# Eight picked tables, an unrolled order of work and a ring of row units in a DLRM kernel

**Profiler page.** How to read it: one execution, slowest core, us unless ns; L and a number is a source line. 1 busy time by engine, 2 the same in 40 slices (tenths; PEclk the granted TensorE clock), 3 DMA queues, 4 the chain that set the end, 5 groups by cost and what they waited for, 6 DMA issues and landing times.

```text
span 575.7 us, 8279 instructions
## 1 busy us (share of the span) xinstructions
PE 406.1 (71%) x2808; PEld 366.2 (64%) x2808; DVE 145.0 (25%) x324; ACT 207.6 (36%) x359; POOL 297.6 (52%) x308
## 2 busy tenths in 40 slices
PE   0031577875497759877679869876679769898797
PEld 0031477764397647776479757775579657797686
DVE  0011763510243005410244005410234005400100
ACT  0022252434034423443225423443225423476333
POOL 6775655656563665667355655667435665600000
PEclk9985787965787998998778888998769888999799
DMA  5544414142521415251421515251422415103520
GB/s 98 144 158 141 135 48 100 42 75 71 139 57 34 95 47 136 53 108 47 96 71 42 94 46 134 53 108 46 100 64 47 97 41 135 50 9 74 116 46 14
DMA packets 61692, 46.19 MB, mean 80 GB/s; under 512 B 41956, under 2 KB 55317, under 8 KB 61674
## 3 DMA queue, kind: packets, MB, share of 16 engines
q0 software_dynamic: 9728, 19.94, 16.8%
q1 hardware_dynamic: 50734, 24.21, 16.4%
q10 hardware_dynamic: 1212, 1.79, 1.1%
HBM read 38.55 MB, written 7.36 MB: 80 GB/s over the span
## 4 chain that ended last, share of the span: by engine, by line
PE 59%; issue 14%; another core or an unknown queue 13%; SPq 8%; DMA 2%; ACT 2%; DVE 2%; ACTq 0%
PE turn_ps L503 22%; PE gram_ps L483 16%; PE mlp_ps L537 13%; PE unit_ps L465 6%; SPq L372 4%; DVE one_hot L738 1%; DMA picked_ids_sb<-picked_ids 1%; PE turn_ps L567 1%; SPq L281 1%; PE gram_ps L567 1%; SPq L301 1%; SPq L313 1%; ACT gram L631 1%; DMA gram_scratch<-gram 1%
## 5 line engine op out<-in xcount | busy, mean ns | idle before, releaser
L414 POOL DMA_INDIRECT rows<-tbl,index x304 | 297.4, 978 | 206.9 <-issue 81.7
L503 PE MATMUL turn_ps<-one_hot,halves 125*128 125x256 f32 x928 | 172.5, 331 | 80.3 <-DVE one_hot L738 37.4
L738 DVE TENSOR_SCALAR one_hot<-picked_ids_sb,row_sb 125x512 fp32r<-125x512 int32 (+1 forms) x272 | 119.7, 467 | 342.8 <-PE turn_ps L503 162.7
L503 PEld LDWEIGHTS turn_ps<-one_hot,halves 125*128 125x128 f32 x928 | 143.2, 224 | 96.7 <-issue 56.9
L483 PE MATMUL gram_ps<-emb 128*108 128x108 f32 x1024 | 130.1, 275 | 19.1 <-issue 14.4
L483 PEld LDWEIGHTS gram_ps<-emb 128*108 128x108 f32 x1024 | 122.6, 190 | 23.8 <-issue 16.3
L620 ACT COPY emb<-unit_ps 128x512 f32<-128x512 f32 (+1 forms) x80 | 86.3, 1081 | 83.1 <-remote 48.3
L631 ACT COPY gram<-gram_ps 108x432 f32<-108x432 f32 x112 | 60.0, 538 | 143.5 <-remote 75.4
L465 PE MATMUL unit_ps<-eye_sb,rows 128*128 128x128 f32 x304 | 53.5, 301 | 25.1 <-DMA eye_sb<-eye 24.5
L537 PE MATMUL mlp_ps<-h,w_sb 128*128 128x256 f32 (+1 forms) x140 | 44.0, 434 | 33.6 <-ACT h L663 30.5
L465 PEld LDWEIGHTS unit_ps<-eye_sb,rows 128*128 128x128 f32 x304 | 41.2, 156 | 30.7 <-DMA eye_sb<-eye 24.5
(11 more groups left out here) (28 smaller groups left out, 69.2 us busy)
## 6 DMA issues: line engine op xcount, KB each, us to landing
picked_ids_sb<-picked_ids SPq DMA_DIRECT2D x24, 250.0 KB
gram_scratch<-gram SPq DMA_DIRECT2D x28, 182.2 KB
rows<-tbl,index POOLq DMA_INDIRECT x304
emb<-tbl SPq DMA_DIRECT2D x6, 500.0 KB
pairs<-gram_scratch SPq DMA_DIRECT2D x21, 117.0 KB
gram_scratch<-gram SPq DMA_DIRECT2D x28, 42.2 KB
x_tile<-x_t SPq DMA_DIRECT2D x16, 64.0 KB
picked_ids_sb<-picked_ids SPq DMA_DIRECT2D x8, 125.0 KB
```

What stands on the lines that cost most here:

```text
L414: nc.gpsimd.indirect_dma_start(out=rows[:, i, PLACE[f] - 1, :], out_offset=None, in_=tables[f], in_offset=bass.IndirectOffsetOnAxis(ap=ind ...
L503: last = nc.tensor.matmul(turn_ps[turn % 2][:, a * CHUNK:(a + 1) * CHUNK], halves[:, half, at:at + DIM], one_hot[:, n % RING, a * CHUNK:(a ...
L738: nc.vector.tensor_scalar(one_hot[:, n % RING, 0:(n1 - n0) * CHUNK], picked_ids_sb[:, n0:n1, :].rearrange("p a m -> p (a m)"), row_sb[:, k ...
```

**Starting point.**

| what | value |
|---|---|
| timed, median of 3 runs | 443.25 us (441.39 to 443.51) |
| span of the profiled execution | 575.7 us |
| TensorE matmul busy | 406.1 us (71%), 2808 instructions |
| GpSimd busy | 297.6 us (52%), 308 instructions |
| ScalarE busy | 207.6 us (36%) |
| VectorE busy | 145.0 us (25%) |
| DMA | 46.19 MB, 304 row gathers |

**Computes.**

```python
e = jnp.stack([tbl_0[ids[:, 0]], ..., tbl_25[ids[:, 25]]], axis=1)   # (2048, 26, 128)
combined = jnp.concatenate([dense[:, None, :], e], axis=1)           # (2048, 27, 128)
inter = jnp.einsum('bfd,bgd->bfg', combined, combined)[:, IU0, IU1]  # 351 pairs
h = jnp.concatenate([dense, inter, dense], axis=1)                   # 607 columns
h = jnp.maximum(h @ W_top1 + b_top1, 0.0)                            # 512
h = jnp.maximum(h @ W_top2 + b_top2, 0.0)                            # 256
y = h @ W_top3                                                       # 1
```

**Patch.** An eighth table (table 1, 1250 rows) is picked instead of gathered: 18 gathers per tile, and the last turn picks two tables in place of one. The loops are unrolled, and a static list is made by `schedule()`. The picked indices get two buffers. The tables are loaded, cast and split turn by turn, each turn followed by its picks. The row buffers become a ring of five units, one tile in all (before: ten). The embeddings have three tile slots in place of four, and the member index moves innermost, so that a copy writes runs of four values (16 bytes). The last two tiles go through the same split MLP as the chunks, tile by tile. Results are stored as whole rows, and the host puts them back in order.

```diff
-TURNS = [([8, 9], 8), ([10, 13], 8), ([19, 21], 8), ([0], 10)]
+TURNS = [([8, 9], 8), ([10, 13], 8), ([19, 21], 8), ([0, 1], 10)]
...
+UNIT_SIZES = [4, 4, 4, 3, 3]
+ROW_SLOTS = 5
+EMB_SLOTS = 3
+ODD_PICKS, SECOND_PICKS = 5, 20
...
+def filler(t):
+    gram = [("gram", t - 1, b) for b in range(GRAM_BATCHES)]
+    if t % 2:
+        c = (t + 1) // 2
+        first = ODD_PICKS if t > 1 else SECOND_PICKS
+        picks = [("pick", c, n) for n in range(first)] if c < CHUNKS else []
+        mlp = [("mlp", (t - 3) // 2, m) for m in MLP_ITEMS] if t > 1 else []
+        if t == TILES - 1:
+            return gram + mlp + [("mlp", LAST_Q, m) for m in MLP_ITEMS]
+        return picks[:2] + gram + merge(mlp, picks[2:])
+    c = t // 2
+    first = ODD_PICKS if t > 2 else SECOND_PICKS
+    return gram + [("pick", c, n) for n in range(first, PICKS)]
...
+def schedule():
+    out = []
+    for u in range(NU):
+        if u < NT:
+            out += [("table", n) for n in turn_tables(u)]
+        out.append(("unit", 0, u))
+        if u < NT:
+            out += [("pick", 0, n) for n in range(PICK_END[u - 1] if u else 0, PICK_END[u])]
+    for t in range(1, TILES):
+        items = filler(t)
+        total = sum(columns(x) for x in items)
+        done, u = 0, 0
+        for x in items:
+            out.append(x)
+            done += columns(x)
+            while u < NU - 1 and done * UNIT_END[-1] >= total * UNIT_END[u]:
+                out.append(("unit", t, u))
+                u += 1
+        out += [("unit", t, v) for v in range(u, NU)]
+    out += [("gram", TILES - 1, b) for b in range(GRAM_BATCHES)]
+    out += [("mlp", LAST_Q + 1, m) for m in MLP_ITEMS]
+    return out
...
-        rows = sb("rows", [P, 2, len(GATHERED), DIM])
-        emb = sb("emb", [P, LAP_TILES, GROUPS, MEMBERS, FEATURES])
-        picked_ids_sb = sb("picked_ids_sb", [PART_ROWS, len(PICKED), CHUNK], I32)
+        rows = sb("rows", [P, ROW_SLOTS, 4, DIM])
+        emb = sb("emb", [P, EMB_SLOTS, GROUPS, FEATURES, MEMBERS])
+        ids_sb = sb("ids_sb", [P, 2, len(PICKED), CHUNK], I32)
...
+            def load_ids(c, turn):
+                if c >= 2 and turn == 0:
+                    sp.wait_ge(one_hot_ready, PICKS * (c - 1))
...
+            for turn in range(NT):
+                for n in turn_tables(turn):
+                    load_table(n)
+                load_ids(0, turn)
...
+            for t in range(TILES):
+                if t < 2:
+                    pool.wait_ge(index_in[t], 16)
+                for u, unit in enumerate(UNITS):
+                    n = NU * t + u
+                    if n >= ROW_SLOTS:
+                        pool.wait_ge(unit_ready, n - ROW_SLOTS + 1)
+                    for a, f in enumerate(unit):
+                        nc.gpsimd.indirect_dma_start(
+                            out=rows[:, n % ROW_SLOTS, a, :], out_offset=None, in_=tables[f],
...
+            build_one_hots(1)
+            for c in range(2, CHUNKS):
+                split_pairs(c - 2)
+                build_one_hots(c)
+            for q in range(CHUNKS - 2, len(SPANS)):
+                split_pairs(q)
```

More of the change, by code:

```diff
@@ L24 @@
 CHUNKS = BATCH // CHUNK
[L25 to L27 removed]
+MEMBERS = 4
+GROUPS = TILE // MEMBERS
 CHUNK_GROUPS = GROUPS * CHUNK_TILES
@@ L51 @@
 PART_KINDS = sorted(set(PARTS_OF.values()))
-RING = 3
 PART_AT = {f: sum(PARTS_OF[g] for g in PICKED[:n]) for n, f in enumerate(PICKED)}
 ALL_PARTS = sum(PARTS_OF[f] for f in PICKED)
+RING = 3
+UNIT_SIZES = [4, 4, 4, 3, 3]
+NU = len(UNIT_SIZES)
+UNIT_END = [sum(UNIT_SIZES[:u + 1]) for u in range(NU)]
+UNITS = [GATHERED[UNIT_END[u] - UNIT_SIZES[u]:UNIT_END[u]] for u in range(NU)]
+ROW_SLOTS = 5
+PLACE = {f: 1 + n for n, f in enumerate(GATHERED + PICKED)}
+EMB_SLOTS = 3
 SHIFTS = (FEATURES - 1) // 2
@@ L68 @@
 MLP_ITEMS = [(acc, k) for acc in range(ACCS) for k in range(LAST_K[acc] + 1)]
[L76 to L85, removed]
+SPANS = [(c * CHUNK, CHUNK) for c in range(CHUNKS - 1)] + [((TILES - 2 + j) * TILE, TILE) for j in range(2)]
+LAST_Q = len(SPANS) - 2
+SCRATCH_DMAS = 2 * MEMBERS
+ODD_PICKS, SECOND_PICKS = 5, 20
 def merge(*lists):
@@ L91, in merge @@
     return [v for _, _, v in sorted(keyed, key=lambda k: k[:2])]
[L94 to L110, removed]
@@ L113, in steps @@
[L113 to L135, removed]
@@ L138, in build, with turn_tables, columns @@
-def build(nc, ids, picked_ids, x_t, tables, w_pairs, w_dense_a, w_dense_b, b1, w2, b2, w3, eye, row_of, out):
-    ids_t = ids.rearrange("(t p) f -> t p f", p=P)
+def turn_tables(turn):
+    n0 = PICKED.index(TURNS[turn][0][0])
+    return range(n0, n0 + len(TURNS[turn][0]))
+def columns(event):
+    kind, which = event[0], event[1:]
+    if kind == "gram":
+        return 4 * BATCH_GROUPS * GROUP_COLS
+    if kind == "pick":
+        return 2 * len(TURNS[PICK_ITEMS[which[1]][0]][0]) * CHUNK
+    q, (acc, k) = which
+    return (3 if acc < H1_TILES and k > 0 else 4) * SPANS[q][1]
@@ L205, in build @@
[L205 to L217, removed]
+        hidden = sb("hidden", [P, H1_TILES + H2_TILES, CHUNK])
+        h1, h2 = hidden[:, 0:H1_TILES], hidden[:, H1_TILES:]
+        y_row = h1[0:1, 0, :]
@@ new lines, in build @@
+        gram_flat = gram[:].rearrange("r s g q -> r (s g q)")
+        tile_cols = MEMBERS * FEATURES * GROUPS
+        last_gram = [gram_flat[:, j * tile_cols:(j + 1) * tile_cols].rearrange(
+            "r (s g q) -> r s g q", s=MEMBERS, g=FEATURES) for j in range(2)]
+        spare = emb[:, EMB_SLOTS - 1].rearrange("d q f s -> d (q f s)")
+        raw_tables = []
+        for f in PICKED:
+            home, first = (spare, TURNS[NT - 1][0][0]) if f in TURNS[NT - 1][0] else (gram_flat, PICKED[0])
+            at = (PART_AT[f] - PART_AT[first]) * DIM
+            raw_tables.append(home[:, at:at + PARTS_OF[f] * DIM])
@@ L222, in build @@
         turn_ps = [pb(f"turn_ps{i}") for i in range(2)]
[L224 to L227, removed]
+        index_in = [sem(f"index_in{i}") for i in range(2)]
+        ids_in = [[sem(f"ids_in{i}_{k}") for k in range(NT)] for i in range(2)]
         table_in = [sem(f"table_in{n}") for n in range(len(PICKED))]
@@ L239, in build @@
[L239 to L256, removed]
@@ L264, in table_half, with emb_place, landed @@
             return halves[:, half, at:at + PARTS_OF[PICKED[n]] * DIM]
-        def early(lap, j, tiles):
-            return isinstance(lap, int) and number(lap, j) < tiles
+        def emb_place(t, place, n):
+            return emb[:, t % EMB_SLOTS, :, place:place + n, :].rearrange("d q f s -> d f q s")
+        def landed(n):
+            return 16 * sum(UNIT_SIZES[m % NU] for m in range(n % ROW_SLOTS, n + 1, ROW_SLOTS))
         block = ctx.enter_context(nc.Block())
@@ new lines, in load_table, with load_x, write_gram @@
+            def load_table(n):
+                f = PICKED[n]
+                sp.dma_start(raw_tables[n], tables[f].rearrange("(p r) d -> p (r d)", r=PARTS_OF[f])
+                             ).then_inc(table_in[n], 16)
+            def load_x(t):
+                if t >= 2:
+                    sp.wait_ge(x_placed, t - 1)
+                sp.dma_start(x_tile[:, t % 2, :], x_t[:, t * TILE:(t + 1) * TILE]).then_inc(x_in[t % 2], 16)
+            def write_gram(own, to):
+                for s in range(MEMBERS):
+                    sp.dma_start(to[0:FEATURES, :, s], own[s:GROUP_COLS:MEMBERS, s]).then_inc(scratch_out, 16)
+                    sp.dma_start(to[FEATURES:FEATURES + SHIFTS, WRAP_F:, s],
+                                 own[s:MEMBERS * SHIFTS:MEMBERS, s, WRAP_F:]).then_inc(scratch_out, 16)
@@ new lines, in read_pairs @@
+            def read_pairs(of, groups, col):
+                n = MEMBERS * groups
+                row = FEATURES * n
+                for k in range(PAIR_TILES):
+                    first = of[1 + PAIR_F * k, PAIR_F * k, 0, :]
+                    src = bass.AP(tensor=first.tensor, offset=first.offset,
+                                  ap=[[row, SHIFTS], [row + n, PAIR_F], [1, n]])
+                    sp.dma_start(raw_pairs[:, k, col:col + n], src
+                                 ).then_inc(pairs_in[k], 16)
@@ L360, in bounce_tile @@
                         sp.wait_ge(pairs_in[k], 16 * CHUNKS)
-                row = FEATURES * TILE
-                for k in range(PAIR_TILES):
-                    first = last_scratch[j, 1 + PAIR_F * k, PAIR_F * k, 0, :]
-                    src = bass.AP(tensor=first.tensor, offset=first.offset,
-                                  ap=[[row, SHIFTS], [row + TILE, PAIR_F], [1, TILE]])
-                    sp.dma_start(last_pairs[:, k, j * TILE:(j + 1) * TILE], src).then_inc(pairs_in[k], 16)
-            load_index(0, 0)
@@ L396, in _, with store @@
-            bounce(CHUNKS - 2, 0)
-            load_last()
-            for j in range(CHUNK_TILES):
-                bounce_tile(j)
+                read_pairs(last_scratch[j], GROUPS, j * TILE)
+            def store(q):
+                at, n = SPANS[q]
```

(218 more changed lines are left out.)

399 lines of the change are left out of this document (113 added, 286 removed).

**After the run.** Slower: a run takes 3.0% more time than it did.

The changed kernel takes 456.71 us (453.07 to 457.16, 4 runs) against 443.38 us (441.39 to 443.51, 4 runs) before: 1.0304 times as long, 95% interval 1.0257 to 1.0352. That is 13.3 us slower. Its profiled execution has a span of 455.1 us, close to the timed runs.

The account below looks back on a forecast made before the run. GpSimd's gathers were taken to pace the steady state: a first stage of 60 us, 14 tiles of 22.5 us and a 57 us tail sum to 432 us, range 405 to 463 us.

Parts of the forecast that it names:

- the sum 60 + 315 + 57 = 432 us: Whole kernel: first stage ending at 60 us, 14 tiles of 22.5 us, and 57 us of last two tiles.
- The baseline: Kernel before: 380 us of gathers, a first stage of about 80 us and an end part explain 443 us.
- The late indices: First stage before: next indices were sent for only at 81.78 us and took 7.33 us.
- the shorter first stage: Start: held indices and turn-by-turn tables end it at an estimated 60 us, against about 80 us before.
- GpSimd still paces the steady state: Middle tiles: 18 gathers take 22.5 us a tile, more than TensorE's 20.3 us, so GpSimd sets the pace.
- its own terms, 38 and 2.2 us: TensorE, two tiles: 38 us with the MLP before, about 2.2 us more for the added picks; 20.3 us a tile.
- way to 463 us: Slower case: TensorE waits add about 1.5 us a tile, first stage ends at 70 us; slower had chance 0.35.
- What the eighth table saves: GpSimd: one table fewer leaves 18 gathers in place of 19, 22.5 us a tile in place of 23.8.
- the ring: Row buffers: one tile deep instead of two, named as standing against the gain, with no size given.
- The tail, 57 us: Last two tiles: gram 6, DRAM trip 16, MLP 5, twice, and a store make 57 us.
- bounce 16: Gram's trip through DRAM: 16 us from first issue to next load, with nothing covering it in the last two tiles.
- ScalarE's copies were put off the path: ScalarE's unit copies: shorter ones are off the path, with no gain counted.

**Why the prediction was wrong.**

The prediction said 432 us, 58% for faster; measured were 456.7 us against 443.4 us. That lies within the stated range of 405 to 463 us, but on the other side of 443.4 us. The main cause of the slowdown is the tail of the new order. The last tile's gram stands behind the MLP of the tile before it, so the last trip of the pair rows through DRAM has nothing beside it: TensorE waits 11.3 us, and the MLP behind the wait runs at half the clock. With that gram alone moved ahead the kernel took 443.7 us, as long as before; the wait fell to 2.7 us and the tail got 9.2 us shorter. The other 3.8 us of that gain fell in the first third, which the edit does not touch, so they are not the tail's.

Term by term the sum 60 + 315 + 57 = 432 us came out as 55.4 + 334.1 + 65.6 = 455.1 us, the span of the profiled execution: the steady state was too short by 19.1 us and the tail by 8.6 us.

**The baseline was not split rightly.** The 443 us were read as 80 us of a first stage, the gathers and a tail, from a profile whose span was 575.7 us. The same order with its loops unrolled took 443.0 us with a span as long, and showed one path: 304 gathers of 1.31 us from 3.4 to 400.9 us, and 42.1 us behind them. The late indices did make TensorE's first stage end near 78 us, but gathers ran on through it into two tiles of row buffers. So the shorter first stage, 55.4 us where 60 were predicted, was a term off the path.

The record of a gather ends before its rows have landed: with the loops unrolled the last record ended at 400.9 us, and TensorE waited for the last rows until 405.8 us. The Trainium skill, "Perfetto Trace Analysis", section "DMA Instruction — SWDGE (GPSIMD)", says that such a record ends when the descriptors are made and not when the data has moved; the trace agrees.

**"GpSimd still paces the steady state", 14 x 22.5 = 315 us: this step failed.** The 14 tiles took 334.1 us (55.4 to 389.5), 23.9 us each. From the third chunk of them on TensorE paced them: 47.9 us a chunk, where the prediction gave TensorE 40.6 us (its own terms, 38 and 2.2 us, make 40.2). It was busy for 44.6 us of that and waited 1.34 us for the one-hots behind the split of the pair rows. Building five one-hots before the split brought a chunk to 46.5 us, the pace of 36 gathers, and the kernel to 448.2 us. In the first two chunks that edit won nothing: a wait of 8.37 us for a one-hot went, and one of 7.54 us for gathered rows came. Even at GpSimd's pace the term was short: 1.25 us is the shortest gather, the mean is 1.29 us in a chunk, so that 18 gathers take 23.2 us and not 22.5 us, about 10 us more in 14 tiles. The prediction's way to 463 us had added waits of TensorE, 1.5 us a tile on top of the gathers, and a first stage of 70 us. Its 24.0 us a tile is near the 23.9 us, but as gathers plus a wait and not as TensorE's own pace, and its 70 us stands against 55.4 us: that 463 us is nearer than the sum is in part luck.

**What the eighth table saves was counted in full.** 16 gathers fewer are worth some 21 us, but GpSimd now waits 20.5 us for TensorE where it had waited 4.5 us; 11.4 us of this fall in two waits before 63 us, with the one-tile ring full while the first stage hangs on tables and weights. No run had a deeper ring in the new order, so what the ring alone costs is not shown. The last gather ended only 5.7 us sooner. With seven tables in the new order the kernel took 452.4 us (449.7 to 455.6), no more than with eight, and the last gather ended 3.2 us later than with eight.

**The tail, 57 us, was mis-sized.** It took 65.6 us, from 389.5 us. The predicted terms were gram 6, bounce 16 and MLP 5 us, twice, and a store. The bounces left less to wait for, 11.3 us in the last tile and nothing in the one before: the 16 us were read up to the load of another tensor, and from the first issue to the MLP the last bounce took 11.0 us. But an MLP of a tile takes 8.5 us at full clock and 15 us at half, not 5, and the MLP of the chunk before, some 13 us (396.4 to 409.3 us), stands in the tail too and was not counted. The old tail was not set beside the new: 42.1 us behind the last gather, with the last gram interleaved with the MLP of an earlier chunk, against 59.9 us. These 17.8 us less the 5.7 us of the gathers are the 12.1 us between the spans. As an estimate, the wait of 11.3 us and the 6.5 us by which the last MLP is slower than that of the tile before (15.5 against 9.0 us) are together as large as the 17.8 us; in the old tail the last MLP ran at a granted clock of 0.99.

With the last gram and the one-hots both moved ahead the kernel took 439.0 us, 1% less than before and still above 432 us.

ScalarE's copies were put off the path. With 16-byte runs a unit's copy fell from 1081 to 546 ns on average, and the kernel still got slower; but no run changes the copies alone, and TensorE still waited for them in each chunk (6.5 us in eight times), so what the shorter copies won is not shown.

Open is why the clock is low in the last MLP. Its mean granted clock was 0.50 when TensorE had waited 11.3 us, 0.55 when it had waited 2.7 us, and 0.53 when spare matmuls filled most of the wait. In the changed kernel it stayed at 0.50 from 437.8 to 447.5 us, while TensorE was busy for 9.66 of these 9.70 us. The Trainium skill, "TensorE: Matmul & The Clock Gate", section "HAM oscillation — how this bites in real kernels", puts such falls in a matmul kernel down to TensorE idling while it waits for a DMA. Here the fall came with the wait mostly filled too, so this case doesn't bear that out as the whole cause.

**What to carry to other kernels.**

Read from the end which engine's chain is the path, and how much follows its last instruction: work taken off that engine is worth only what the next engine has room for, and a reordered tail can cost more than it wins. In an order written as a list, the last item's long round trip through memory should be started before the last independent work, not behind it. A shared engine that does the work for a late consumer ahead of that for an early one (here the pair split ahead of the next one-hots) puts a wait into every turn.

**What the runs showed that was not expected.**

The profiled execution of the kernel with hardware loops took 575.7 us where its timed runs took 443.4 us; with the loops unrolled the two agreed, 443.0 us each. The stalls in that first profile, such as the 8.43 us in the chain at 206 us, are not in the profile of the unrolled kernel.

In every run of the new order the last MLP was at a mean granted clock of 0.50 to 0.60, while the MLP of the tile before it, with the same matmuls, ran at full clock. In the old order, unrolled, the last MLP ran at 0.99. Spare matmuls that held the clock at 1.00 until 433 us did not change this: 0.53 from 433.6 us on.
